# Moving the first layernorms' two large outputs from VectorE to ScalarE

**Trace summary.** How to read it: one execution, slowest core, us unless ns; L and a number is a source line. 1 busy time by engine, 2 the same in 40 slices (tenths; PEclk the granted TensorE clock), 3 DMA queues, 4 the chain that set the end, 5 groups by cost and what they waited for, 6 DMA issues and landing times.

```text
span 6587.9 us, 71065 instructions; the slowest of 8 cores (6554.5 to 6587.9 us)
## 1 busy us (share of the span) xinstructions
PE 5559.5 (84%) x25792; PEld 2633.0 (40%) x25792; DVE 2127.4 (32%) x3789; ACT 1465.6 (22%) x2032; POOL 13.1 (0%) x28
## 2 busy tenths in 40 slices
PE   0669897898978988899888998779987898978989
PEld 0234443344434443344443444434443344433444
DVE  1241332413333134322344223342233513324132
ACT  0222112321123111232122221222112221123211
POOL 0000000000000000000000000000000000000000
PEclk9789998999988999899998999889998899989999
DMA  9991351123502245122441224411342214512234
GB/s 137 138 160 56 120 160 74 77 83 112 189 26 90 77 126 181 45 83 76 128 155 64 77 87 129 143 64 64 112 141 106 77 52 125 160 74 77 84 112 150
DMA packets 162374, 690.50 MB, mean 105 GB/s; under 512 B 19122, under 2 KB 19251, under 8 KB 133940
## 3 DMA queue, kind: packets, MB, share of 16 engines
q1 hardware_dynamic: 158260, 608.37, 28.6%
q0 software_dynamic: 3776, 77.60, 6.9%
HBM read 696.38 MB, written 77.59 MB: 117 GB/s over the span
## 4 chain that ended last, share of the span: by engine, by line
PE 78%; DVE 9%; issue 5%; DMA 4%; ACT 3%; another core or an unknown queue 1%; DVEq 0%; SPq 0%; ACTq 0%; POOL 0%; POOLq 0%
PE pb L350 30%; PE pb L946 13%; PE pb L1134 10%; PE pb L1122 10%; PE pb L1217 9%; PE pb L403 3%; PE pb L430 2%; DMA REG<-s_fd 2%; DVE REG L758 1%; PE pb L691 1%; DVE X L809 1%; DMA M1R<-s_outp 1%; DMA CB_G<-c_gate_b 1%; DMA REG<-w_state 1%
## 5 line engine op out<-in xcount | busy, mean ns | idle before, releaser
L946 PE MATMUL pb<-M1R,TTR 128*128 128x512 bf16 x4096 | 887.1, 379 | 9.7 <-ACT M1R L367 8.9
L350 PE MATMUL pb<-FMB,REG 128*128 128x512 bf16 x4096 | 891.4, 380 | 3.5 <-DMA REG<-s_mlp 2.4
L350 PE MATMUL pb<-REG,M1R 128*128 128x512 bf16 x3072 | 706.0, 394 | 171.0 <-DVE REG L764 123.1
L1122 PE MATMUL pb<-FMB,REG 128*128 128x512 bf16 x3072 | 725.7, 379 | 7.5 <-DVE FMB L1070 7.5
L1134 PE MATMUL pb<-FMB,REG 128*128 128x512 bf16 x3072 | 725.7, 379 | 0.2 <-DVE M1R L1171 0.2
L1217 PE MATMUL pb<-M1R,REG 128*128 128x512 bf16 x3072 | 675.1, 380 | 29.0 <-DMA REG<-s_fd 22.8
L1166 DVE TENSOR_SCALAR REG<-pb 128x512 f32<-128x512 f32 x384 | 265.7, 692 | 1088.9 <-PE pb L1134 1086.6
L962 DVE TENSOR_SCALAR TTR<-pb,CB_M 128x512 f32<-128x512 f32 x128 | 96.1, 751 | 1573.5 <-PE pb L946 1573.5
L946 PEld LDWEIGHTS pb<-M1R,TTR 128*128 128x128 bf16 x4096 | 400.0, 98 | 493.6 <-issue 14.9
L350 PEld LDWEIGHTS pb<-FMB,REG 128*128 128x128 bf16 x4096 | 401.4, 98 | 488.6 <-issue 11.7
L403 PE MATMUL pb<-IDF,TTR 128*128 128x128 f32 x1024 | 201.7, 353 | 420.5 <-DVE TTR L527 343.3
(11 more groups left out here) (100 smaller groups left out, 3093.6 us busy)
## 6 DMA issues: line engine op xcount, KB each, us to landing
TTR<-s_mlp SPq DMA_DIRECT2D x128, 1024.0 KB, 4.8
REG<-s_fg SPq DMA_DIRECT2D x384, 256.0 KB, 2.7
REG<-s_fu SPq DMA_DIRECT2D x384, 256.0 KB, 2.7
REG<-s_fd SPq DMA_DIRECT2D x128, 768.0 KB, 5.0
TTR<-x_in SPq DMA_DIRECT2D x16, 2048.0 KB, 10.4
M1R<-s_gate SPq DMA_DIRECT2D x8, 4096.0 KB, 13.3
REG<-s_mlp SPq DMA_DIRECT2D x16, 2048.0 KB, 12.2
REG<-s_mlp SPq DMA_DIRECT2D x8, 4096.0 KB
```

The lines of the kernel that those rows point to most:

```text
L350: ins = t.matmul(psum[bank][:, 0:512], wsb[:, w_tile(m, k) * P:(w_tile(m, k) + 1) * P], rhs_fn(s, k), start=(k == 0), stop=(k == n_k - 1))
L946: ins = t.matmul(psum[bank][:, 0:512], A_RING[:, slot + k * P:slot + (k + 1) * P], M1[:, k * 512:(k + 1) * 512], start=(k == 0), stop=(k = ...
L1122: ins = t.matmul(psum[bg][:, 0:512], W_BIG[:, sg_slot + k * P:sg_slot + (k + 1) * P], FMB[:, k * 1024 + s * 512: k * 1024 + (s + 1) * 512] ...
```

**Old kernel.**

| what | value |
|---|---|
| time before, median of 2 runs | 6929.2 us (6787.7 and 7070.69) |
| time of the profiled execution | 6590.54 us |
| its span, slowest core (core 2) | 6587.9 us |
| spans of the 8 cores | 6554.5 to 6587.9 us |
| mean granted TensorE clock | 0.931 to 0.933 |
| busy: TensorE matmul / VectorE / ScalarE | 84% / 32% / 22% |
| chain that ended last: TensorE / VectorE / ScalarE / DMA | 78% / 9% / 3% / 4% |
| TensorE's transposes (L403) waiting for T2 (L527) | 343.3 us in 9 waits, the longest 125.3 us |

**Computes.**

```python
x = x + attn(_layernorm(x))           # _layernorm without weights
x = x + ffn(_layernorm(x))            # gate, up, silu, down; int8-like weights / 127

def attn(z):                          # z is already normalized once
    xn = layernorm(z, norm1_w, norm1_b)          # normalized a second time
    gate, gate_gate = split(xn @ gate_w + gate_b); silu on both
    u  = (xn * gate) @ state_w + state_b
    Bm = gate_gate @ state_w + state_b
    delta = softplus(mean(xn @ state_w + state_b))
    y = scan(h = exp(-delta) * h + delta * Bm * u)
    z = z + y @ out_w + out_b
    x2 = layernorm(z, norm2_w, norm2_b)
    return z + gelu(x2 @ mlp_w1 + mlp_b1) @ mlp_w2 + mlp_b2
```

**Patch.**

`AC` is a new small tile for a per-row scale and bias. VectorE works out the scalars of both normalizations in one go, and ScalarE writes T2 and then Z, both straight from T1, each as four activations of 128x1024 (scale * x + bias). T2 no longer reads Z. X1gen needs only the scalars now, and what reads Z or overwrites T1 waits for ScalarE's mark. ScalarE's new section stands where the chain stands, in the order of emission.

```diff
@@ -160,6 +160,7 @@
         MV = small("MV", [P, 32], F32)
         ZS = small("ZS", [P, 16], F32)
         RS = small("RS", [P, 8], F32)
+        AC = small("AC", [P, 16], F32)
         WSA = small("WSA", [P, 8], F32)
         BSB = small("BSB", [1, 4], F32)
         MAGIC = small("MAGIC", [P, 4], I32)
@@ -453,6 +454,7 @@
                         pr.wait(sy, "sync", mk)
                 else:
                     pr.wait(sy, "sync", CM[f"x1g{b}_0"])
+                    pr.wait(sy, "sync", CM[f"zx{b}_0"])
                 CM[f"x{b}_{s}"] = pr.dma(
                     sy, "sync", "ql",
                     T1[:, :], x_in[b, s].rearrange("p tt d -> p (tt d)"))
@@ -489,47 +491,50 @@
                                      MVA[:, s * 4:s * 4 + 4], 1.0, None, ALU.add),
                     "dve", 1)
                 pr.wait(dv, "dve", CM[f"ln1c{b}_{s}"])
+                m4_ = pr.inc(dv.tensor_mul(RS[:, 0:4], MVA[:, s * 4:s * 4 + 4],
+                                           MVA[:, s * 4:s * 4 + 4]), "dve", 1)
+                pr.wait(dv, "dve", m4_)
+                m5_ = pr.inc(dv.tensor_mul(RS[:, 0:4], RS[:, 0:4],
+                                           BN2A[:, s * 8 + 1:s * 8 + 8:2]), "dve", 1)
+                pr.wait(dv, "dve", m5_)
+                m6_ = pr.inc(dv.tensor_scalar(RS[:, 0:4], RS[:, 0:4], EPS, None,
+                                              ALU.add), "dve", 1)
+                pr.wait(dv, "dve", m6_)
+                rsqrt_newton(dv, RS[:, 4:8], RS[:, 0:4])
+                pr.inc(dv.tensor_mul(AC[:, s * 4:s * 4 + 4],
+                                     MVA[:, s * 4:s * 4 + 4], RS[:, 4:8]),
+                       "dve", 1)
+                CM[f"ln1f{b}_{s}"] = pr.inc(
+                    dv.tensor_mul(AC[:, 8 + s * 4:8 + s * 4 + 4],
+                                  MVA[:, 8 + s * 4:8 + s * 4 + 4], RS[:, 4:8]),
+                    "dve", 1)
+                pr.wait(dv, "dve", CM[f"ln1f{b}_{s}"])
             dve_sec(fv)
 
-            def fa2(dv):
+            def fzt(ac):
+                pr.wait(ac, "act", CM[f"ln1f{b}_{s}"])
+                for mk in reg_free["T2"]:
+                    pr.wait(ac, "act", mk)
+                ins = None
+                for tau in range(NTT):
+                    ins = ac.activation(
+                        T2[:, tau * 1024:(tau + 1) * 1024],
+                        T1[:, tau * 1024:(tau + 1) * 1024], AF.Identity,
+                        scale=AC[:, s * 4 + tau:s * 4 + tau + 1],
+                        bias=AC[:, 8 + s * 4 + tau:8 + s * 4 + tau + 1])
+                CM[f"t1{b}_{s}"] = pr.inc(ins, "act", 1)
                 for mk in reg_free["Z"]:
-                    pr.wait(dv, "dve", mk)
+                    pr.wait(ac, "act", mk)
                 ins = None
                 for tau in range(NTT):
                     g = s * NTT + tau
-                    m_c = BN2A[:, s * 8 + 2 * tau:s * 8 + 2 * tau + 1]
-                    rst = MVA[:, s * 4 + tau:s * 4 + tau + 1]
-                    ins = dv.tensor_scalar(
+                    ins = ac.activation(
                         Z[:, g * 1024:(g + 1) * 1024],
-                        T1[:, tau * 1024:(tau + 1) * 1024], m_c, rst,
-                        ALU.subtract, ALU.mult)
-                CM[f"zx{b}_{s}"] = pr.inc(ins, "dve", 1)
-                pr.wait(dv, "dve", CM[f"zx{b}_{s}"])
-            dve_sec(fa2)
-
-            def fv3(dv):
-                pr.wait(dv, "dve", CM[f"zx{b}_{s}"])
-                m0 = pr.inc(dv.tensor_mul(RS[:, 0:4], MVA[:, s * 4:s * 4 + 4],
-                                          MVA[:, s * 4:s * 4 + 4]), "dve", 1)
-                pr.wait(dv, "dve", m0)
-                m1_ = pr.inc(dv.tensor_mul(RS[:, 0:4], RS[:, 0:4],
-                                           BN2A[:, s * 8 + 1:s * 8 + 8:2]), "dve", 1)
-                pr.wait(dv, "dve", m1_)
-                m2_ = pr.inc(dv.tensor_scalar(RS[:, 0:4], RS[:, 0:4], EPS, None,
-                                              ALU.add), "dve", 1)
-                pr.wait(dv, "dve", m2_)
-                rsqrt_newton(dv, RS[:, 4:8], RS[:, 0:4])
-                for mk in reg_free["T2"]:
-                    pr.wait(dv, "dve", mk)
-                ins = None
-                for tau in range(NTT):
-                    g = s * NTT + tau
-                    ins = dv.tensor_scalar(T2[:, tau * 1024:(tau + 1) * 1024],
-                                           Z[:, g * 1024:(g + 1) * 1024],
-                                           RS[:, 4 + tau:4 + tau + 1], None,
-                                           ALU.mult)
-                CM[f"t1{b}_{s}"] = pr.inc(ins, "dve", 1)
-            dve_sec(fv3)
+                        T1[:, tau * 1024:(tau + 1) * 1024], AF.Identity,
+                        scale=MVA[:, s * 4 + tau:s * 4 + tau + 1],
+                        bias=MVA[:, 8 + s * 4 + tau:8 + s * 4 + tau + 1])
+                CM[f"zx{b}_{s}"] = pr.inc(ins, "act", 1)
+            act_sec(fzt)
             reg_free["T2"] = [CM[f"t1{b}_{s}"]]
             if not defer_x1gen:
                 emit_X1gen(b, s)
@@ -538,7 +543,7 @@
             def fg(dv):
                 if x1_store_marks[s] is not None:
                     pr.wait(dv, "dve", x1_store_marks[s])
-                pr.wait(dv, "dve", CM[f"zx{b}_{s}"])
+                pr.wait(dv, "dve", CM[f"ln1c{b}_{s}"])
                 ins = None
                 for tau in range(NTT):
                     g = s * NTT + tau
@@ -550,7 +555,7 @@
                 CM[f"x1g{b}_{s}"] = pr.inc(ins, "dve", 1)
             dve_sec(fg)
             if s == 1:
-                reg_free["T1"] = [CM[f"x1g{b}_{s}"]]
+                reg_free["T1"] = [CM[f"x1g{b}_{s}"], CM[f"zx{b}_{s}"]]
 
         def emit_A_tail_sub(b, s, xn_marks):
             fills = tm_to_fm_pe(T2, [CM[f"t1{b}_{s}"]], "act")
@@ -799,6 +804,7 @@
 
                 def fcons(dv, s=s, fills=fills, xb_marks=xb_marks):
                     pr.wait(dv, "dve", CM[f"x1g{b}_{s}"])
+                    pr.wait(dv, "dve", CM[f"zx{b}_{s}"])
                     for i in range(NTT * 2):
                         tau, cg = divmod(i, 2)
                         bank = (4, 5)[cg]
```

**Outcome.** Change in run time: +1.6%.

The changed kernel is slower by 1.55%: the ratio to the kernel before is 1.0155, with a 95% interval of 1.0112 to 1.0198. The profiled execution took 6699.46 us, against 6590.54 us before; its slowest core is again core 2.

A forecast was written before the change was run, and what follows sets the result against it. TensorE was taken to bound the kernel; half 0's 6.5 us and half 1's 3.9 us, seven times, sum to 73 us (1.1%), which on a median before of 6,929 us gives 7,000 us, range 6,640 to 7,130.

The forecast's parts named there:

- Half 0, predicted 6.5 us a boundary: In the second down-projection, evictions wait behind ScalarE's eight passes until 988.5, so TensorE's fifth group stalls about 6.5 us.
- a low clock after the stalls: At the block boundaries, the way to lose more than 2%: 19 us per boundary; chance of that outcome 0.11.
- the gap between Z's end and T2's start: In half 0's layernorm, 4.7 us, used to place the scalars for both outputs near 976.1.
- Half 1, predicted 3.9 us: At each boundary, T2 ends at 1040.1 against 1039.5, and the transposes' eviction stands behind Z, 3.9 us later.
- Recurring table loads: In ScalarE's order, a 1.28 us load ahead of the new passes, and another ahead of the down-projection's evictions.
- its strongest way to end not slower: On ScalarE, table loads don't recur where Identity follows Identity and passes overlap more: about 6,920 us.
- The start of the kernel absorbed its share: At the kernel's start, which waits for transfers, the change's share of delay is absorbed; no size given.
- The sum, 73 us: Over seven passages between blocks, 7 x (6.5 + 3.9) = 73 us slower, 1.1%.

**Why the prediction was right, and what it left out.**

**The main cause of the 1.55% is position in ScalarE's order.** ScalarE runs in order of emission, and for each half of a block eight passes (4.64 us for T2, which TensorE transposes, and 4.62 for Z) with a table load (1.28 us) were put ahead of evictions that free the banks TensorE needs: half 0's ahead of those of the FFN's down-projection, half 1's Z ahead of those of its own transposes. At the first boundary, the first of seven passages from one block to the next, the fifth group of the down-projection waited 6.48 us for its bank, where it had started freely before. In all, TensorE waited 45.8 us for these evictions on the slowest core, against 5.5 (27.8 to 48.3 us on the eight cores, against 0 to 5.5). With the same passes left on ScalarE but half 0's put behind the fourth eviction and half 1's Z behind its transposes' evictions, that wait was at most 5.8 us on any core, and the kernel took 35 us more than before instead of 90, on the same chip.

**Half 0, predicted 6.5 us a boundary: right on the stall, short on the cost.** The forecast was that the first eviction of the down-projection comes late, behind the eight passes, and that TensorE stalls until then. The stall came out at 6.48 us on the first boundary and at 3.41 to 7.14 us on the seven of that core, but from the down-projection's start to the transposes the first boundary grew by 8.2 us. The step that was mis-sized is the stall taken as a pure wait. During it the granted clock fell, and the first 3 us of matmuls behind it ran at 0.50: 48 matmuls took 11.93 us instead of 10.52, and over the run the down-projection's matmuls rose from 675.1 to 687.3 us. The prediction had named a low clock after the stalls only as a way to lose more than 2%; it is there, but short. With half 0 alone on ScalarE the kernel lost 0.81% (0.61 to 1.01), 56 us by the medians of its three runs and four of the kernel before, where 7 x 6.5 = 46 had been forecast. (One reading was slightly off: the gap between Z's end and T2's start, taken as 4.7 us, is 4.9 in half 0's rows.)

The clock's fall and return agree with the Trainium skill, "TensorE: Matmul & The Clock Gate", Part 1, whose table has two levels, 1.2 and 2.4 GHz, chosen by how busy the engine has been; here the granted clock was 1.00 ahead of the stall and 0.50 behind it.

**Half 1, predicted 3.9 us: right.** The forecast was that T2 is no earlier on ScalarE and that the evictions of the transposes come 3.9 us later, behind Z. VectorE's two passes were gone from the chain, yet T2 was no earlier: TensorE waited 21.66 us ahead of its transposes, 21.14 before. The evictions of the transposes then stood behind Z, and the second group of eight transposes waited 4.57 us instead of 1.45. The boundary grew by 3.3 us there. With half 1 alone on ScalarE the kernel lost 0.38% (0.18 to 0.58), 28 us, as forecast (7 x 3.9 = 27; 7 x 3.3 would be 23).

**Recurring table loads: right.** The prediction counted a table load for each new section; its strongest way to end not slower was that none comes where Identity follows Identity. One stood ahead of each new section and again ahead of the evictions behind it (973.59 and 984.06 us, 1.28 us each), and the passes overlapped no more than in the FFN's layernorm. The Trainium skill, "ScalarE activation tables: per-element evaluation and per-set limits", Table sets in the compiler and the runtime, says that the back end places the loads per block. If an emitted section is such a block, the trace agrees: a new section got a load, while passes that were put inside the down-projection's evictions got none (with Z put later, an eviction at 989.83 us and Z's passes at 991.75).

**The start of the kernel absorbed its share: right on the slowest core.** There the first block's gate matmuls began at 219.49 us before and at 219.16 us after. On cores 1, 3, 5 and 7, which had begun at 211.95 to 213.40 us, they began 3.5 to 7.5 us later; but the first boundary's down-projection began no later in the mean of the eight cores (955.0 us before, 954.1 after).

**The sum, 73 us.** Measured: about 83 us as the sum of the two halves run alone, 90 us with both when the changed kernel was run again on another chip, and 1.55% (1.12 to 1.98), about 102 us, in the first comparison. The forecast of 1.1% is just under that interval's lower end. The 10 to 17 us missing from the sum are mainly the matmuls at the low clock: in the profile of the second run the down-projection's took 688.0 us, against 675.2 before (means of the cores with complete records). In the profiled execution of the first comparison cores 0 to 3 also had a granted clock of 0.923, the others 0.929, and the first MLP matmuls took up to 916.1 us, against 886.6; on the other chip the two groups of cores were alike (0.928 and 0.929). The forecast of 7,000 us and its range of 6,640 to 7,130 also hold, with 6,873 us as the median, but that is no test: they rest on a median before whose two runs lie 4% apart, which is far more than the change is worth.

**What stays open.** With half 0's passes behind the evictions 35 us were left, of which about 8 show as waits of half 1 at the boundaries and 9 as matmul time at a slightly lower clock. The rest is not assigned, and what lowers the clock there isn't known.

**What to carry to other kernels.**

Before work is moved to an engine with a low busy share, look at what stands behind it in that engine's order: here 9.3 us of passes a half on a ScalarE that was 22% busy, in place of 5.7 us on VectorE, made the kernel 90 us longer, because evictions waited behind them. Compare the moment at which the moved work ends with the moment at which the bank behind it is needed; if it ends later, emit it behind the evictions that are needed first. Price a new stall of TensorE of some microseconds at more than its length, since matmuls behind it can run at half the clock for a while (here 48 of them took 11.93 us instead of 10.52).

**What the runs showed of the hardware.**

A stall of 6.5 us dropped TensorE's granted clock to 0.50 for the first 3 us of matmuls behind it. With Z put behind the evictions, one of 2.01 us left the 47 matmuls behind it at 10.52 us, but on another core one of 2.13 us was followed by 48 matmuls in 12.21 us. ScalarE's four passes of 128x1024 took 4.64 us from and to f32 and 4.62 us to bf16, so the narrower output saved nothing, while VectorE had taken 2.74 us for the first output (from bf16) and 2.98 for the second. The Trainium skill, "ScalarE: Activation LUTs", What ACT_TABLE_LOAD costs, gives a time per activation that doesn't depend on the type; the trace agrees, with means of 1230 ns (f32) and 1226 ns (bf16).
